# Eight gathers ahead instead of four, and 128-row operands for the weight-spreading matmuls

### Which function is being tuned?

```python
# first FFN (1024 tokens, 8 experts, 128 -> 512 -> 128)
probs = softmax(x @ w_gate + b_gate)
route_p, route_idx = max(probs), argmax(probs)
h = relu(einsum('nd,edm->enm', x, W1) + b1[:, None, :])
y = einsum('enm,emd->end', h, W2) + b2[:, None, :]
out = y[route_idx, arange(n)] * route_p[:, None]

# last FFN (gated), two experts of eight per token, weights normalised
h = silu(x @ gate_w[e] + gate_b[e]) * (x @ up_w[e] + up_b[e])
out += we[:, None] * (h @ down_w[e] + down_b[e])
```

### What was edited?

The number of gathers issued ahead of the first scatter goes from four to eight, with a semaphore for each of the eight. The operands of the spreading matmuls (the selection matrix and the turned router weights) get 128 rows instead of 16. The added rows are zero: the selection matrix comes so from DRAM, and the tile of the turned weights has a place of its own, is cleared once by GpSimd at the start, and is written in rows 0 to 15 as before. A constant that no stage reads is dropped.

```diff
-GATHERS = 4
+GATHERS = 8
...
-        sel16 = sb("sel16", [16, 12 * P], F16)
+        sel16 = sb("sel16", [P, 12 * P], F16)
+        wT_full = sb("wT_full", [P, TOK], F16)
...
-        wT16 = kbd[0:16, 832:832 + TOK // 2].bitcast(F16)
+        wT16 = wT_full[0:16, :]
...
+        wT_zeroed = sem("wT_zeroed")
...
         def _(pool):
             chain = Chain(pool, pool_chain)
+            pool.memset(wT_full[:, :], 0.0).then_inc(wT_zeroed, 1)
...
                     mm(psum[:, 6 + k % 2, :], sel16[:, (off + e) * P:(off + e + 1) * P],
-                       wT16[:, half * HALF:(half + 1) * HALF], start=True, stop=True).then_inc(s["spread"], 1)
+                       wT_full[:, half * HALF:(half + 1) * HALF], start=True, stop=True).then_inc(s["spread"], 1)
...
             def router_copy(st):
                 s = S[st]
                 dve.wait_ge(*s.at("wT", 1))
+                dve.wait_ge(wT_zeroed, 1)
                 dve.tensor_copy(wT16[:, :], psum[0:16, 7, :].bitcast(F16)).then_inc(s["wTsb"], 1)
...
-    c["ones_row"] = np.ones((P, P))
...
-    sel = np.zeros((16, 12, P), np.float16)
+    sel = np.zeros((P, 12, P), np.float16)
...
-    d["sel16"] = sel.reshape(16, 12 * P)
+    d["sel16"] = sel.reshape(P, 12 * P)
```

More of the change, by code:

```diff
@@ L92, in _small_layout @@
         ("ffn2_router", 8), ("ffn3_router", 8),
-        ("cond0_wg", 8), ("cond3_wg", 8), ("condT", BATCH), ("ffn0_brow", 8), ("ones_row", P),
+        ("cond0_wg", 8), ("cond3_wg", 8), ("condT", BATCH), ("ffn0_brow", 8),
         ("pre1_g", 1), ("post1_g", 1), ("pre2_g", 1), ("post2_g", 1), ("ln1_g", 1), ("ln1_b", 1), ("ln2_g", 1),
```

### What did one profiled run look like?

One profiled execution on the slowest core, in us unless ns is written; L12 is line 12 of the kernel. 1 busy time (PEld: TensorE's weight loads), 2 busy tenths in 40 slices (PEclk: granted clock), 3 DMA queues, 4 the chain that ended last, 5 costly groups with the idle time before them and its releaser, 6 DMA issues. The chain is left out here.

```text
span 746.5 us, 10238 instructions
## 1 busy us (share of the span) xinstructions
PE 622.3 (83%) x2996; PEld 324.3 (43%) x2996; DVE 515.4 (69%) x1136; ACT 463.2 (62%) x860; POOL 156.3 (21%) x155
## 2 busy tenths in 40 slices
PE   4974666499997999979899877779999788699995
PEld 4422555347643344435565356632444352212442
DVE  3798432565418599984984268585999969735998
ACT  6545433255957999965559455258999636355763
POOL 1241444754500000027044303100000024100000
PEclk9996776699997999999989999979999969855999
DMA  8502111100011011100000000000110110000110
GB/s 334 182 0 92 26 29 33 43 1 1 0 41 49 30 58 56 41 16 1 0 1 1 0 1 0 1 30 28 32 54 28 53 44 0 22 0 22 43 42 29
DMA packets 10380, 27.39 MB, mean 37 GB/s; under 512 B 1888, under 2 KB 4192, under 8 KB 10080
## 3 DMA queue, kind: packets, MB, share of 16 engines
q1 hardware_dynamic: 9232, 23.75, 9.2%
q0 software_dynamic: 960, 1.97, 1.1%
q10 hardware_dynamic: 144, 1.15, 0.4%
HBM read 24.76 MB, written 2.10 MB: 36 GB/s over the span
## 5 line engine op out<-in xcount | busy, mean ns | idle before, releaser
L697 PE MATMUL psum<-in_hi,w_hi 128*128 128x512 f16 x264 | 108.1, 409 | 11.6 <-DVE h L1399 4.4
L698 PE MATMUL psum<-in_lo,w_hi 128*128 128x512 f16 x264 | 108.1, 409 | 0.0
L699 PE MATMUL psum<-in_hi,w_lo 128*128 128x512 f16 x264 | 107.8, 408 | 0.0
L1283 DVE TENSOR_TENSOR h_lo<-h,h_hi 128x512 f16<-128x512 f32 x128 | 87.1, 688 | 13.1 <-ACT h L1852 11.4
L1852 ACT ACTIVATE h<-psum,w_bias 128x512 f32<-128x512 f32 x128 | 87.2, 684 | 1.3 <-PE psum L699 1.0
L697 PE MATMUL psum<-h_hi,w_hi 128*128 128x512 f16 x180 | 71.2, 396 | 9.9 <-DVE h_lo L1406 8.4
L698 PE MATMUL psum<-h_lo,w_hi 128*128 128x512 f16 x180 | 71.0, 395 | 0.0
L699 PE MATMUL psum<-h_hi,w_lo 128*128 128x512 f16 x180 | 70.8, 393 | 0.0
L1850 ACT ACTIVATE h_hi<-psum,w_bias 128x512 f16<-128x512 f32 x80 | 55.2, 689 | 14.3 <-PE psum L699 12.5
L697 PEld LDWEIGHTS psum<-in_hi,w_hi 128*128 128x128 f16 x264 | 26.7, 101 | 57.4 <-issue 22.4
L1972 ACT ACTIVATE oT<-psum,small 64x512 f32<-64x512 f32 x64 | 43.5, 680 | 3.0 <-PE psum L954 1.7
(11 more groups left out here) (265 smaller groups left out, 1364.2 us busy)
## 6 DMA issues: line engine op xcount, KB each, us to landing
w_stage<-in_ffn_w SPq DMA_DIRECT2D x16, 514.5 KB, 3.2
w_stage<-in_ffn_w SPq DMA_DIRECT2D x8, 386.5 KB, 2.9
q<-in_ffn_w SPq DMA_DIRECT2D x6, 512.0 KB, 12.2
w_stage<-in_cond_w SPq DMA_DIRECT2D x2, 960.0 KB, 6.5
att_w<-in_att_w SPq DMA_DIRECT2D x1, 1120.0 KB, 10.2
att_w<-in_att_w ACTq DMA_DIRECT2D x1, 1120.0 KB, 5.0
vbd<-in_ffn_w SPq DMA_DIRECT2D x2, 512.0 KB, 15.4
small<-in_small SPq DMA_DIRECT2D x1, 642.0 KB, 3.6
```

Of the source, the lines that this page charges most:

```text
L697: mm(out, w[0], x[0], start=start, stop=False)
L698: mm(out, w[0], x[1], start=False, stop=False)
L699: return mm(out, w[1], x[0], start=False, stop=stop)
L1283: tt(h_lo[:, r, :], h32[:, r, :], h_hi[:, r, :], ALU.subtract).then_inc(s["hid"], 1)
```

### How fast was the old version?

| | |
|---|---|
| time, median of 3 runs | 742.39 us (742.01 to 744.65) |
| time of the profiled execution | 748.29 us, span 746.5 us |
| mean granted TensorE clock | 0.894 |
| PE busy | 622.3 us (83%), 2996 matmuls |
| DVE busy | 515.4 us (69%) |
| ACT busy | 463.2 us (62%) |
| POOL busy | 156.3 us (21%) |

### Did it help?

The kernel now needs 4.3% less time.

The changed kernel took 711.5 us (median of 4 runs, 710.62 to 712.36); the kernel before took 743.12 us beside it. The ratio is 0.9573, 95% interval 0.955 to 0.9596: 31.6 us, or 4.3%, faster. The span of the profiled execution fell from 746.5 to 710.5 us, by 36.0 us and so by more than the medians did: the profiled execution of before took 748.29 us, 5 us more than its median, that of after 712.36 us, about 1 us more.

A forecast was written before the change was run, and what follows sets the result against it. The prediction took TensorE's waits on late gathers in the routed FFN and a half clock in the last FFN as bounds, both on the path. It summed 742.4 - 18.5 - 11 = 713 us, range 702 to 728.

The forecast's parts named there:

- Waits on the gathers would go: Routed FFN: eight gathers ahead remove 20.3 of TensorE's 22.4 us of gather waits; 18 to 19 us off the time.
- The next bound is near: Routed FFN, per block: 2.5 us for TensorE's 26 matmuls, about 2.7 us for GpSimd's gather and scatter with gaps, now decoupled.
- 128 rows would let the clock rise in the last FFN: Last FFN's first expert pair: 16-row spreading matmuls keep clock at 0.50; 128 rows save 11 us, about 0.75 likely.
- the floor that the forecast took from ScalarE: Last FFN's first expert pair: with the clock risen, 32 us shrink towards ScalarE's 17.1 us.
- The sizes of the two parts: Whole kernel: 18.5 us from gathers in the routed FFN and 11 us from the last FFN's clock, both subtracted from 742.4 us.
- Wider operands cost little: Start of kernel: 0.35 MB larger selection table, about 1 us of transfers off the path, and one memset on idle GpSimd.
- The way to the slower side: Gather burst only moves waits to scatters, clock stays at half, larger load delays start 1 us: 743.5 us; slower 0.02.

### Why was the prediction right?

The forecast was 713 us (702 to 728), the measurement 711.5 us. The main cause of the 31.6 us is that gathers are issued earlier: with four of them ahead and all else as changed the kernel took 730.6 us, with eight 711.5 us, so 19.1 us. The 128-row operands, with the cleared tile that holds one of them, bring the rest: by themselves they took the kernel from 743.3 to 730.6 us, 12.7 us. Most of it is the clock of the last FFN, where the way from the first to the last of the 16 spreading matmuls fell from 27.4 to 15.6 us.

**Waits on the gathers would go (18 to 19 us).** Right. GpSimd's gather loads the rows of a block of tokens, its scatter stores the results; with more gathers ahead of the first scatter the rows should lie ready when TensorE comes to them. TensorE had waited 22.4 us for gathers and waits 2.0 us now. What counts is a loop from one gather to the next. In the kernel before, GpSimd's timeline reads (start, duration, instruction, idle before and what ended it):

```profile
92.94 1.00 POOL L660 DMA_INDIRECT token_results<-big,route_idx  x1 [3.46 <-DVE big L1699]
94.24 0.97 POOL L653 DMA_INDIRECT big<-token_rows,route_idx  x1 [0.30 <-issue]
96.65 1.00 POOL L660 DMA_INDIRECT token_results<-big,route_idx  x1 [1.44 <-DVE big L1699]
```

The scatter waits 3.46 us for a result, and the next gather goes out right behind it; TensorE waits for that gather's rows, and the next results come from TensorE. With four gathers ahead two blocks share the loop, and TensorE turned (transposed) a block every 4.42 us (79.6 to 128.2 us, 11 blocks). With five it was 3.11 us, with eight 2.43 us (79.6 to 106.3 us). In the changed kernel GpSimd no longer waits there:

```profile
82.70 1.18 POOL L656 DMA_INDIRECT big<-token_rows,route_idx  x1 [0.31 <-issue]
84.27 1.02 POOL L663 DMA_INDIRECT token_results<-big,route_idx  x1 [0.39 <-DVE big L1703]
85.60 1.15 POOL L656 DMA_INDIRECT big<-token_rows,route_idx  x1 [0.30 <-issue]
87.06 1.00 POOL L663 DMA_INDIRECT token_results<-big,route_idx  x1 [0.30 <-issue]
```

Nine gathers are out before the first scatter. With four, five, six and eight gathers the waits (after the first block) were 20.3, 7.5, 1.7 and 0 us, the times 730.6, 716.4, 713.1 and 711.5 us: the first gather more brings three quarters.

That 19.1 us came out so close to the forecast is in part luck. In the routed stage TensorE's idle time fell by 18.2 us, as forecast, but the same 396 matmuls also took 3.8 us less, the clock there being 0.86 instead of 0.72, which the forecast did not have. With eight gathers the stage ended 21.6 us earlier than with four, and later stages gave some 2.5 us back, which it did not have either; of that no run shows the cause.

**The next bound is near: 2.5 us for a block's matmuls, 2.7 us for GpSimd's pair.** This said how fast the loop can get: TensorE's work on a block, and GpSimd's scatter and gather. Right in size: 2.43 and 2.6 us were measured. That GpSimd's pair no longer sets the pace held for eight gathers; with six, its 2.6 us did, and left 1.7 us of waits.

**128 rows would let the clock rise in the last FFN (11 us, 0.75 likely).** Right, with one correction. Spreading matmuls lay the router's weights out over 128 partitions. The forecast was that those with 16 rows do not lower a full clock but keep a half one from rising. Before, the clock stood at 0.50 for 32 us with TensorE busy for 31.93 of them; after the change the same work took 19 us at 0.95, with ScalarE busy for 16.48 of them, near the floor that the forecast took from ScalarE. From the first to the last of the 16 spreading matmuls it was 14.9 us instead of 27.4. The page "TensorE: Matmul & The Clock Gate" of the Trainium skill says in Part 1 (What's actually happening) that the slow clock is the default and that activity releases it, and its table goes by busy or idle; by that rule alone the busy stretch should have run at full clock. The trace before differs, and the measurement decides: the clock stayed at 0.50 through a stretch that the profile shows as busy, while 16-row matmuls stood among the others. With eight gathers and 16-row operands the half clock came back, 719.14 us; with the 16-row matmuls placed two steps later, behind the rise, the clock stayed full and the time was 714.25 us. So it is shown that 16-row operands among 128-row ones keep the half clock, and that they do not lower a full one. The correction is that they delay the rise and do not prevent it: in the traced run with 16 rows it came in the midst of them. What it is in them that does so stays open. The starts around each 16-row matmul lie 0.1 us further apart than elsewhere (the last section has the rows), and no run separates the few rows from these gaps.

**The sizes of the two parts don't simply add.** 18.5 + 11 was close to 31.6, but the parts depend on the kernel they are measured in: 128 rows brought 743.3 - 730.6 = 12.7 us with four gathers and 719.1 - 711.5 = 7.6 us with eight. The traces fit a delay of the clock that is not always the same: with 16 rows the way from the first to the last spreading matmul took 27.4 us in the kernel before and 23.5 us with eight gathers. That this makes up the whole difference is not shown.

**Wider operands cost little.** Right, and the forecast missed that they also gain apart from the clock. A spreading matmul took 385 ns before and 379 ns after (medians of 64), its weight load 91 and 98 ns. The Trainium skill says of the load in "TensorE: Matmul & The Clock Gate", section LDWEIGHTS (loading the stationary operand), that its time goes by columns, not by rows. The trace agrees within 7 ns. But from the matmul ahead of a spreading one to the matmul behind it, 16 rows took 0.63 us and 128 rows 0.43 us, both at full clock.

**The way to the slower side** (waits move to the scatters, the clock stays at half, 743.5 us; 742.4 and 1 us make 743.4) did not come: GpSimd's idle time before scatters fell from 31.8 to 10.0 us, and the clock rose.

### What carries over to other kernels?

When an engine waits for loads that another queue issues behind a result, measure the loop from one load to the next and divide it by the number of blocks that share it (here two with four gathers ahead, three with five): the lead is enough once that falls below the pace of every engine in it, here at six to eight, with five doing three quarters. Where TensorE is busy without a gap and yet at half clock, look at the shapes in that stretch: filling the operands up to 128 rows with zeros cost nothing that these runs show, and where that can't be done, placing the narrow matmuls behind the rise of the clock brought 4.9 of 7.6 us.

### What did the runs show of the hardware that was not expected?

**A narrow matmul among wide ones costs time beside its own.** TensorE's timeline (start, duration, instruction) at full clock, first with 16-row operands placed late, then in the changed kernel:

```profile
637.60 0.38 PE L702 MATMUL psum<-in_hi,w_lo 128*128 128x512 f16 x1
637.91 0.38 PE L747 MATMUL psum<-wT_full,sel 16*128 16x512 f16 x1
638.23 0.39 PE L700 MATMUL psum<-h_hi,w_hi 128*128 128x512 f16 x1
...
640.57 0.38 PE L702 MATMUL psum<-in_hi,w_lo 128*128 128x512 f16 x1
640.78 0.38 PE L747 MATMUL psum<-wT_full,sel 128*128 128x512 f16 x1
641.00 0.38 PE L700 MATMUL psum<-in_hi,w_hi 128*128 128x512 f16 x1
```

The durations are alike, but the starts are 0.31 and 0.32 us apart with 16 rows and 0.21 and 0.22 us with 128: 0.2 us for each spreading matmul. So the 12.7 us of the 128-row operands are not the clock of the last FFN alone. In the second FFN, at full clock in both, the way from the first to the last of its 16 spreading matmuls was 16.1 us before and 15.4 us after; in the first conditioner, with 8 of them, 6.7 and 5.7 us. How much of this reaches the end was not measured by itself; the 2.75 us by which the kernel with narrow matmuls behind the rise stays above the changed one hold it and the other place together.

**A full clock helped the routed loop little.** In the changed kernel 39 matmuls took 4.0 us at clock 0.50 (103 ns each) and 88 took 8.0 us at 1.00 (91 ns each); the columns are length of the window, busy time and number of instructions on PE, PEld, DVE, ACT and POOL, clock, DMA share, GB/s:

```profile
77.00:81.00 4.00, 4.00 (x39) 3.73 (x37) 1.19 (x2) 2.83 (x11) 3.08 (x4) 0.50 0.20 49
84.00:92.00 8.00, 7.99 (x88) 5.88 (x87) 4.04 (x10) 5.32 (x19) 6.11 (x6) 1.00 0.19 53
```

Its TensorE timeline at full clock shows where the time goes:

```profile
90.06 0.23 PE L700 MATMUL psum<-in_hi,oT 128*128 128x128 f16 x1
90.12 0.22 PE L701 MATMUL psum<-in_hi,oT 128*128 128x128 f16 x1
90.18 0.23 PE L702 MATMUL psum<-in_hi,oT 128*128 128x128 f16 x1
90.31 0.23 PE L700 MATMUL psum<-in_hi,oT 128*128 128x128 f16 x1
```

Within a group of three on the same columns the starts are 60 ns apart, from group to group 130 ns; at half clock they are 100 to 110 ns apart throughout. Each group's weights are addressed by a register that holds the block's expert; whether that is the cause was not tried.
